# Rows normalised with mean and rstd, moved loads, and a reordered down projection in a fused RWKV block on eight cores

## The edit

- VectorE and GpSimd normalise by subtracting the mean and multiplying by rstd, so the bias is not computed; three unused constants and a wait go with it.
- The loads of the last five jobs (left-over tiles of w_down) are issued by ScalarE instead of SyncE, and the loads of hidden blocks 11 to 13 a little later.
- The reads of s and x for the first four steps wait until all but two jobs are rounded, and those of the other steps until the transposes of the last job have landed.
- FS has twelve buffers, ScalarE runs two more SiLUs between the last jobs, and VectorE takes its first four sums behind the last product and not ahead of it.
- The last 6 matmuls of steps 0 to 7 are split by output column: columns 0 to 383 wait for three row tiles of w_down, columns 384 to 511 for the fourth.

```diff
@@ -432,7 +428,7 @@
         for a in range(2):
             i = 2 * p + a
             eng.tensor_scalar(xn[p % 2][:, D * a:D * (a + 1)], xt[p % 4][:, D * a:D * (a + 1)],
-                              rstd[:, i:i + 1], nbias[:, i:i + 1], OP.mult, OP.add).then_inc(xn_ready, 1)
+                              mean[:, i:i + 1], rstd[:, i:i + 1], OP.subtract, OP.mult).then_inc(xn_ready, 1)
 
     def vec_R():
         def sums_of_tile_1():
@@ -454,12 +450,6 @@
             vec.wait_ge(msq_ready, p + 1)
             vec.scalar_tensor_tensor(var[:, c], pair_stats(1, p), 1.0 / D, msq[:, c], OP.mult,
                                      OP.subtract).then_inc(var_ready, 1)
-
-        def biases(p):
-            c = slice(2 * p, 2 * p + 2)
-            vec.wait_ge(rstd_ready, p + 1)
-            vec.scalar_tensor_tensor(nbias[:, c], pair_stats(0, p), -1.0 / D, rstd[:, c], OP.mult,
-                                     OP.mult).then_inc(nbias_ready, 1)
 
         def inverses(p):
             b = p % 2
@@ -512,8 +502,7 @@
             vec.memset(xnT[:, XW * j:XW * j + OFF], 0.0).then_inc(edge_set, 1)
         sums_of_tile_1()
         moments(0)
-        biases(0)
-        vec.wait_ge(nbias_ready, 1)
+        vec.wait_ge(rstd_ready, 1)
         normalise(vec, 0)
         for p in range(NP):
             if p == 0:
@@ -524,14 +513,10 @@
                 inverses(p)
             else:
                 inverses(p)
-            if p >= 1 and p + 1 < NP:
-                biases(p + 1)
             vec.wait_ge(xnb_cast, 2 * (p + 1))
             scaled(p)
             if p >= 1:
                 tail(p - 1)
-            if p == 0:
-                biases(1)
             if p == 2:
                 vec_consts()
             if p == 5:
@@ -540,7 +525,6 @@
         vec.wait_ge(xnb_cast, 2 * NP)
         for b in range(2):
             vec.wait_ge(xn_turned[b], 16 * NT // 2)
-        vec.wait_ge(const_set, 8)
         difference(0)
         difference(1)
         tail(NP - 1)
@@ -574,7 +558,8 @@
     def pool_R():
         pool_consts()
         for p in range(NP):
-            pool.wait_ge(nbias_ready, p + 1)
+            pool.wait_ge(mean_ready, p + 1)
+            pool.wait_ge(rstd_ready, p + 1)
...
@@ -582,7 +567,7 @@
             for a in range(2):
                 i = 2 * p + a
                 pool.tensor_scalar(xnb[p % 2][:, D * a:D * (a + 1)], xt[p % 4][:, D * a:D * (a + 1)],
-                                   rstd[:, i:i + 1], nbias[:, i:i + 1], OP.mult, OP.add).then_inc(xnb_cast, 1)
+                                   mean[:, i:i + 1], rstd[:, i:i + 1], OP.subtract, OP.mult).then_inc(xnb_cast, 1)
             if 1 <= p <= 2:
                 load_w(p - 1)
 
@@ -952,7 +937,7 @@
     HF = D // 2
     STEPS = [(0, i) for i in range(NT)] + [(1, i) for i in reversed(range(NT))]
     NSTEP = len(STEPS)
-    NSX, NFS = 4, 8
+    NSX, NFS, NOA = 4, 12, 8
     UL = 36
     NA = 18 * 128
 
...
@@ -1036,26 +1026,26 @@
         eng.dma_start(out_h.ap()[128 * i:128 * (i + 1), HF * q:HF * (q + 1)], FS[k % NFS][:, :]
                      ).then_inc(y_out[k % NFS], 16)
 
-    HEADS = {36: (0,), 37: (1, 2), 38: (3, 4), 39: (5, 6), 40: (7, 8), 41: (9,), 42: (10,), 43: (11,)}
-    EVACS = {NJ - 5: 2, NJ - 4: 6}
+    HEADS = {36: (0,), 37: (1, 2), 38: (3, 4), 39: (5, 6), 40: (7, 8), 41: (9,), 42: (10,)}
+    EVACS = {NJ - 5: 2, NJ - 4: 6, NJ - 2: 1, NJ - 1: 1}
+    FIRST_REFILL = NUJ
     OUT_LEAD = 3
-    SUMS_AMID = 4
...
 
     def sp_G():
-        def load(q):
...
@@ -1089,19 +1079,19 @@
                                  transpose=True).then_inc(q_out[q % 3], 16)
 
         sp.wait_ge(k_done, NH)
-        load(0)
-        load(1)
+        load(sp, 0)
+        load(sp, 1)
         sp.wait_ge(v_done, NH)
-        load(2)
+        load(sp, 2)
         sp.wait_ge(r_done, 2 * NCh)
         sp.wait_ge(xqT_out, 16 * NT)
         sp.dma_start(xqT[:, :].rearrange("p (i d) -> p i d", i=NT),
                      xqT_d.ap().rearrange("i p d -> p i d")).then_inc(xqT_in, 16)
         for q in range(NJ):
-            if q + NXB < NJ:
-                load(q + NXB)
+            if q + NXB < NUJ:
+                load(sp, q + NXB)
             store(q)
-        for k in range(NFS, NSTEP):
+        for k in range(NOA, NSTEP):
             out_store(sp, k)
 
     def pool_G():
@@ -1132,7 +1122,10 @@
             pool.wait_ge(s_out[b], 16 * (NT // 2))
         pool.wait_ge(gateup_done, NU)
         pool.wait_ge(hp_ready, 2 * NU)
+        pool.wait_ge(rounded, NJ - 2)
         for k in range(NSTEP):
+            if k >= NSX:
+                landed(pool, NJ - 1)
             s_load(k)
             x_load(k)
 
@@ -1208,6 +1201,10 @@
             act.activation(QU[q % 2][:, 0:NW[q]], XB[q % NXB][:, 0:NW[q]], AF.Identity,
                            bias=nbig[:, 0:1]).then_inc(rounded, 1)
 
+        def refill(q):
+            if FIRST_REFILL <= q + NXB < NJ:
+                load(act, q + NXB)
+
         def move_s(v):
             ps = PS[slot_of[("s", v)] % 2]
             act.wait_ge(s_done, v + 1)
@@ -1233,14 +1230,15 @@
             if q >= NLEAD - 3:
                 silu(q - (NLEAD - 3))
             rounds(q)
+            refill(q)
         for u in range(NU):
             if u + 3 < NU:
                 silu(u + 3)
                 for i in HEADS.get(u + 3, ()):
                     load_head(act, i)
-            elif u < NU - 1:
-                load_head(act, 11 + u + 3 - NU + 1)
             rounds(q_of_unit[u])
+            refill(q_of_unit[u])
+        load_head(act, 11)
         k = 0
         for q in range(NUJ, NJ):
             if q == NUJ:
@@ -1249,15 +1247,18 @@
                 final_silu(k)
                 k += 1
             rounds(q)
+            refill(q)
+            if q < NUJ + 2:
+                load_head(act, 12 + q - NUJ)
             if q >= NJ - 3 and q < NJ - 1:
                 act.wait_ge(rounded, q + 1)
                 load_head(act, 14 + q - (NJ - 3))
-        for j in range(OUT_LEAD):
-            out_store(act, j)
-        for k in range(NFS, NSTEP):
+        j = 0
+        for k in range(k, NSTEP):
+            while k >= NFS and j < min(NOA, k - NFS + OUT_LEAD):
+                out_store(act, j)
+                j += 1
             final_silu(k)
-            if k - NFS + OUT_LEAD < NFS:
-                out_store(act, k - NFS + OUT_LEAD)
 
     def bank(k):
         return PS[k % 8 // 4][:, 512 * (k % 4):512 * (k % 4 + 1)]
@@ -1266,6 +1267,8 @@
         act.wait_ge(down_done, k + 1)
         if k >= NFS:
             act.wait_ge(y_out[k % NFS], 16 * (k // NFS))
+        elif k > 8:
+            act.wait_ge(rounded, NJ - 11 + k)
         act.activation(FS[k % NFS][:, :], bank(k), AF.Silu).then_inc(f_ready, 1)
 
     def final_sum(k):
@@ -1331,15 +1334,12 @@
             inverses(q)
             scaled(q)
             products(q - 1)
-            if q == NJ - 1:
-                for k in range(SUMS_AMID):
-                    final_sum(k)
         products(NJ - 1)
-        for k in range(SUMS_AMID, NSTEP):
+        for k in range(NSTEP):
             final_sum(k)
 
     def pe_D():
-        def down(k, n0, n1):
+        def down(k, n0, n1, c0=0, c1=HF):
             q, i = STEPS[k]
             if k >= 8 and n0 == 0:
                 pe.wait_ge(f_ready, k - 7)
@@ -1348,10 +1348,10 @@
             if n1 == NNC and k < NT:
                 landed(pe, q_of_unit[UL + i // 2])
             for n in range(n0, n1):
-                last = pe.matmul(bank(k), h_block(i, n),
-                                 wdT[:, D * n + HF * q:D * n + HF * (q + 1)],
-                                 start=(n == 0), stop=(n == NNC - 1))
-            if n1 == NNC:
+                last = pe.matmul(bank(k)[:, c0:c1], h_block(i, n),
+                                 wdT[:, D * n + HF * q + c0:D * n + HF * q + c1],
+                                 start=(n == 0), stop=(n == NNC - 1 and c1 == HF))
+            if n1 == NNC and c1 == HF:
                 last.then_inc(down_done, 1)
 
         pe.wait_ge(silu_ready, NU - 1)
@@ -1362,9 +1362,12 @@
                 pe.wait_ge(silu_ready, NU)
                 pe.wait_ge(up_ready, NU)
             down(k, 0, 16)
+        landed(pe, d_job(range(3), NF))
+        for k in range(8):
+            down(k, 16, NNC, 0, 384)
         landed(pe, d_job(range(4), NF))
         for k in range(8):
-            down(k, 16, NNC)
+            down(k, 16, NNC, 384, HF)
         for k in range(8, NSTEP // 2):
             down(k, 0, NNC)
         landed(pe, d_job(range(4, 8), 2048))
@@ -1379,7 +1382,7 @@
     sp_G(); pool_G(); pe_G(); act_G(); vec_G()
     pe_D()
     for b in range(NFS):
-        sp.wait_ge(y_out[b], 16 * (NSTEP // NFS))
+        sp.wait_ge(y_out[b], 16 * len(range(b, NSTEP, NFS)))
     return nc
```

More of the change, by code:

```diff
@@ L81, in build_nc @@
     tmr, tmk, tmv, td, tf, lng, lnb = vecs
-    omt = {w: sb("omt_" + w, [128, NCh]) for w in "rkv"}
     tmx = {"r": tmr, "k": tmk, "v": tmv}
@@ L143, in vec_consts @@
```

(42 more changed lines are left out.)

## The computation

```python
xn = _layernorm(x, axis=-1)                       # (x - m) / sqrt(v + eps)
xr, xk, xv = (xn * mix_w + shifted(xn) * (1 - mix_w) for w in "rkv")
r, k, v = xr @ W_r.T, xk @ W_k.T, xv @ W_v.T
outs = scan(step, ...)                            # WKV recurrence over 2048 tokens
normed = per-head norm of sigmoid(r) * outs, with gamma and beta
s = normed @ W_o.T
def fp4_linear(x, w):                             # both sides: blocks of 16, max-scaled, rounded to E2M1
    return einsum('bsk,nk->bsn', fp4_quant_dequant(x), fp4_quant_dequant(w))
gate, y = fp4_linear(xn, w_gate), fp4_linear(xn, w_up)      # 1024 -> 2816
g = silu(fp4_linear(silu(gate) * y, w_down))                # 2816 -> 1024
return x + s * g
```

## The kernel as it stood

| what | value |
|---|---|
| runs, us | 880.08, 877.17, 897.72 |
| profiled execution, time, us | 880.66 |
| its span on the slowest core, us | 879.5 (cores 867.4 to 879.5) |
| busy: PE, DVE, ACT, POOL, us | 697.2, 766.8, 593.6, 316.0 |
| chain that ended last | DVE 49%, issue 21%, PE 13%, DMA 7%, ACT 5% |
| mean granted TensorE clock, slowest core | 0.967 |

### Its profile

The page is one execution under the profiler, slowest core; times in us unless marked ns, Lnnn a source line. Parts: engine busy times, 40 slices in busy tenths (PEclk is TensorE's granted clock), DMA queues, the critical chain, the costliest instruction groups (busy, mean ns, idle before and its releaser), DMA issues.

```text
span 879.5 us, 10989 instructions; the slowest of 8 cores (867.4 to 879.5 us)
## 1 busy us (share of the span) xinstructions
PE 697.2 (79%) x3266; PEld 322.1 (37%) x3266; DVE 766.8 (87%) x610; ACT 593.6 (67%) x526; POOL 316.0 (36%) x301
## 2 busy tenths in 40 slices
PE   0000097999999437999999999999998895998997
PEld 0000033444444113854444444444443342443443
DVE  5899998799999999899999999999999999973552
ACT  5986987888888735777877777786876663721211
POOL 3844001755554401124434434444433431022430
PEclk9999998999999759899999999999999997999999
DMA  9898333975441975966776768787879999989992
GB/s 207 169 237 180 96 96 87 116 97 72 37 37 18 214 249 155 268 138 145 208 174 159 205 164 214 148 212 168 196 190 257 267 219 261 222 191 221 268 373 88
DMA packets 212187, 154.45 MB, mean 176 GB/s; under 512 B 179600, under 2 KB 179600, under 8 KB 212128
## 3 DMA queue, kind: packets, MB, share of 16 engines
q1 hardware_dynamic: 172112, 99.12, 49.5%
q0 software_dynamic: 36560, 43.10, 22.5%
q10 hardware_dynamic: 3456, 11.54, 3.9%
HBM read 90.27 MB, written 34.60 MB: 142 GB/s over the span
## 4 chain that ended last, share of the span: by engine, by line
DVE 49%; issue 21%; PE 13%; DMA 7%; ACT 5%; SPq 2%; POOL 2%; DVEq 1%; ACTq 0%; POOLq 0%
DVE QO L1311 13%; DVE AM L1286 13%; PE P L1351 7%; DVE RA L1298 5%; PE P L627 5%; DVE GA L785 3%; DMA wdT<-QO 3%; DVE WS L800 2%; DVE RH L773 2%; DVE kmax L382 2%; POOL DK L595 2%; DVE SA L1292 2%; DMA xt<-x 1%; DMA xnT<-xnb 1%; PE P L1181 1%
## 5 line engine op out<-in xcount | busy, mean ns | idle before, releaser
L1181 PE MATMUL P<-wT,xqT 128*128 128x512 bf16 (+1 forms) x1536 | 308.6, 363 | 15.4 <-ACT sE L1227 8.1
L1181 PEld LDWEIGHTS P<-wT,xqT 128*128 128x128 bf16 x1536 | 150.7, 99 | 173.2 <-issue 20.7
L1203 ACT ACTIVATE XB<-XB,big 128x2048 f32<-128x2048 uint16 (+2 forms) x56 | 110.5, 1973 | 53.0 <-DVE XB L1303 53.0
L627 PE MATMUL P<-mix_k,wk 128*128 128x512 bf16 x256 | 59.2, 391 | 109.8 <-DVE mix_k L506 109.8
L1351 PE MATMUL P<-wdT,hh 128*128 128x512 bf16 x576 | 130.9, 381 | 14.5 <-DMA wdT<-QO 13.6
L1303 DVE SCALAR_TENSOR_TENSOR XB<-XB,RA 128x2048 f32<-128x2048 f32 (+2 forms) x56 | 126.2, 2254 | 5.7
L1311 DVE SCALAR_TENSOR_TENSOR QO<-QU,SA 128x2048 bf16<-128x2048 bf16 (+2 forms) x56 | 125.8, 2247 | 3.3 <-ACT QU L1208 3.2
L1286 DVE TENSOR_REDUCE AM<-XB 128x128 f32<-128x2048 f32 (+2 forms) x56 | 125.5, 2241 | 0.3 <-DMA XB<-wd 0.3
L1122 POOL TENSOR_TENSOR XB<-GS,sE 128x768 f32<-128x768 f32 x44 | 80.0, 1818 | 117.0 <-DVE QO L1311 117.0
L1208 ACT ACTIVATE QU<-XB,nbig 128x2048 uint16<-128x2048 f32 (+2 forms) x56 | 110.4, 1972 | 8.2
L1351 PEld LDWEIGHTS P<-wdT,hh 128*128 128x128 bf16 x576 | 56.3, 98 | 83.8 <-issue 17.0
(11 more groups left out here) (121 smaller groups left out, 912.2 us busy)
## 6 DMA issues: line engine op xcount, KB each, us to landing
XB<-wg SPq DMA_DIRECT2D x22, 512.0 KB, 4.5
XB<-wu SPq DMA_DIRECT2D x22, 512.0 KB, 4.3
hqT_d<-HT POOLq DMA_DIRECT2D x36, 256.0 KB, 2.9
hh<-hqT_d ACTq DMA_DIRECT2D x16, 576.0 KB, 5.6
xt<-x SPq DMA_DIRECT2D x16, 512.0 KB, 9.5
s_d<-sR POOLq DMA_DIRECT2D x16, 512.0 KB, 6.3
XB<-wd SPq DMA_DIRECT2D x16, 512.0 KB, 5.2
sL<-s_d POOLq DMA_DIRECT2D x32, 256.0 KB, 8.9
```

Of the source, the lines that this page charges most:

```text
L627: last = pe.matmul(ps[:, p_off + 512 * q:p_off + 512 * (q + 1)], wch[w][c % 2][:, 128 * j:128 * (j + 1)], mix[w][:, S * j + t_off + 512 * ...
L1181: last = pe.matmul(ps[:, 1024 * g + w * a:1024 * g + w * (a + 1)], xqT[:, D * (ti + a) + 128 * j:D * (ti + a) + 128 * (j + 1)], wT[n % 3][ ...
L1203: act.activation(XB[q % NXB][:, 0:NW[q]], XB[q % NXB][:, :].bitcast(U16)[:, 1:2 * NW[q]:2], AF.Identity, bias=big[:, 0:1], scale=UP).then_ ...
```

## Timing with the edit

The kernel became slower: 929.02 us (median of four runs, 922.77 to 942.65) against 878.62 us (876.45 to 897.72) for the kernel before beside it. The profiled execution took 923.32 us; its slowest core has a span of 922.3 us, the eight spans lie between 909.0 and 922.3 us.

What follows compares the result with a forecast made beforehand. The prediction took TensorE's down projection and the transposes feeding it to bound the end. It summed 880 - 14 (down projection) - 2 (VectorE's biases and constants) = 864 us, with a range of 857 to 874 us.

Steps and rivals of the forecast that it cites:

- the first stage counted as 2 us gained: First stage: VectorE, busy without a pause, loses eight biases and the constants; 2 us off the kernel.
- The 2 us for biases and constants: VectorE, first stage: eight biases at 0.15 us, about as much idle time before them, and the constants; 2 us saved.
- The 14 us from the down projection: Down projection: 10 + 4 us standing and about 4 us half clock removed, 2 us added; net 16, counted as 14.
- the standing of TensorE: Down projection: TensorE's two stops for transposes, 10.08 us at 733.7 and about 4 us until 810.85, removed.
- the time at half clock: After each TensorE stop, matmuls at half clock for some 3 us, about 2 us lost each time; about 4 us removed.
- The cost of splitting by column: Down projection: the split adds 48 more, shorter matmuls on TensorE, estimated at 2 us.
- strongest way to no gain: Kernel's end: crowded reads and stores slow the sums to 3.0 us each; they end near 879, kernel about 881 us.
- The range of 857 to 874 us: Whole kernel: range around the predicted 864 us; faster by over 2% 0.41, within 2% 0.56.
- Slower had a chance of 0.03: Whole kernel: chance 0.03 that the change makes it slower, beside 0.41 faster by over 2% and 0.56 within 2%.
- the forecast for the end: Down projection to kernel end: 14 us gained, with the held reads' sums ending near 861 us, just when TensorE ends.

Runs made afterwards that it cites:

- the first round of those eight forms: Kernel before plus a probe ahead of GpSimd's first stage: eight tensor_scalar forms, twice each, on 128x1024 f32; second round 1.19 to 3.79 us per form.

## Review

### Why the prediction was wrong

The main cause first. The kernel got slower by 5.1% (ratio 1.0514) because GpSimd takes 3.8 us for a pass of (subtract, mult) over 128x1024 and 1.2 us for the same pass as (mult, add). There are 30 such passes in the first stage, 77 us more of work; 25 us of it went into time that GpSimd had idle, and the first key matmul moved from 109.1 to 158.8 us. It was shown from both sides: the form alone, put into the kernel before, gave 929.75 us beside 879.85 us; the change with the bias back took 0.9865 of the time before; and the change with a negated mean and (add, mult) brought the passes back to 1.2 us and the key matmul to 107.8 us. With VectorE standing still, GpSimd's (subtract, mult) took 3.79 us and its (mult, add) 1.19 us, so the price is that of the form.

1. **The step that failed: the first stage counted as 2 us gained.** The prediction took 2 us off for the first stage. It looked at what left VectorE (eight biases at 0.15 us) and took the normalising passes, whose operations were swapped, as costing the same. It had no term for GpSimd at all, and no rival. On VectorE the passes do cost the same (0.81 and 1.61 us in either form); on GpSimd they cost three times as much, and GpSimd makes 30 of the 32. With -2 replaced by the +50 measured, the sum would have been 916 us, against 923 us for the profiled execution; of the 7 us left, 4 are the down projection's, told under 3, and 2 the stage between's, where one core alone took 606.2 us and the others 591.9 to 595.8 us. The Trainium skill, GPSIMD Engine Reference, section 4.1 (Engine selection), calls GpSimd with one input "roughly line-rate": for (mult, add) the trace agrees, 1.19 us against 1.21 us in the mean of VectorE's two passes; for (subtract, mult) it does not, at 3.78 us, and the measurement decides.

2. **The 2 us for biases and constants.** With (add, mult) and no bias the key matmuls started at 107.8 us, with the bias put back at 108.9 us: about 1 us, within a spread of 3 us between cores. The sign came out as forecast, though not clear of that spread, and the size was about half of the 2 us. VectorE's waits for rstd fell from 1.9 to 0.8 us, but on the slowest core with (add, mult) it waited 0.9 us for GpSimd's bf16 pass and 0.6 us for ScalarE's sums, which it had not done before: a part of the time saved turned into other waits.

3. **The 14 us from the down projection.** Mechanism right, size too large: the down projection became 10.1 us shorter (165.8 to 155.7 us, mean of the cores), and 10.6 us with the bias back. The term that was mis-sized most is the standing of TensorE. The prediction removed 14 us of it, read from the slowest core, and allowed 2 us to stay; in the mean of the cores TensorE had stood 11.8 us for transfers, and still stood 3.9 us after (from nothing to 7.9 us), so 8 us went and not 12. The other is the time at half clock, counted as 4 us. What is left of the 10.1 us beside the standing is some 2 us, an estimate from these means. On the slowest core before, right behind TensorE's two stops, the granted clock was 0.70 from 744 to 748 us and 0.57 from 811 to 815 us; by these shares 1.2 and 1.7 us were lost there, about 3 us together and not 4.

   A part of the standing that stayed is a new wait, for block 15 of the hidden rows. On core 0 of the kernel after it was issued at 816.03 us and took 12.7 us to land; TensorE was ready for it 6 us behind the issue, stood 6.8 us, and made the next 18 matmuls in 5.68 us instead of 4.05. On the slowest core before it was issued at 771.46 and TensorE came to it at 788.65 us, 17 us later, so that it never showed. Core 0 after, its wait for a transfer from 740 us on, and TensorE's timeline around it:

```profile
PE P L1351 <- DMA hh<-hqT_d: 6.8, 1, 6.8
```

```profile
817.46 4.05 PE L1351 MATMUL P<-wdT,hh 128*128 128x512 bf16 x18
821.56 0.81 PE L1351 MATMUL P<-wdT,HT 128*128 128x512 bf16 x3
829.15 5.68 PE L1351 MATMUL P<-wdT,hh 128*128 128x512 bf16 x18 [6.78 <-DMA hh<-hqT_d]
```

   The cost of splitting by column, put at 2 us, did not show: the 96 split matmuls took 10.2 us where 48 whole ones would have taken 10.7 us.

4. **What the held reads give.** The prediction held the reads of s and x back so that the transposes of w_down would land sooner, and the run without this bears it out: with the reads released and the bias back, the down projection was 7.4 us longer in the mean of the cores (7.4 of the 10.6 us gained there), TensorE waited 9.0 us for transfers and not 3.4, and the kernel was 13 us slower, at the time of before (ratio 1.0015). The other parts of the change at the end leave 3.2 us of the 10.6, together and untested one by one. The prediction's strongest way to no gain, that the sums could not catch up and would end near 879 us and the kernel take 881, did not come: the last sum ends 2.5 us behind TensorE's last matmul, as it had before.

5. **Range and chances.** The range of 857 to 874 us covered errors of the end alone. The kernel with the bias back took 867.96 us in its profiled execution, inside it. Slower had a chance of 0.03, and the one thing named against a gain was the sums; that the forecast for the end came near its size does not mend the step that failed. A swap of operations on an engine that makes 30 passes of it in a stage without slack, and no row for the new form, was an open term and should have had a share of its own.

### What to carry to other kernels

An instruction whose operations change is a new instruction with an unknown price, above all on GpSimd: if no row shows that form on that engine, it is a term with a range and a rival, even where the arithmetic is the same. On GpSimd the rows here say: write a two-step affine pass as a multiplication and an addition, in either order, and turn the sign of the scalar instead of subtracting. At the end of a kernel, transfers that are needed late and issued early can cost more than they save; holding them back until the critical transposes have landed was worth 13 us here.

### What the runs showed of the hardware

- GpSimd's tensor_scalar over 128x1024 f32 with both scalars from SBUF: 1.19 us for (mult, add), (add, mult) and (mult, mult); 3.78 to 3.79 us for (mult, subtract), (subtract, mult) and (add, add); 2.84 us for mult alone and 2.85 us for subtract alone. One operation fewer made the pass 2.4 times as long.
- An output in bf16 mattered little to either form: 1.25 and 1.20 us for (mult, add), 3.81 and 3.78 us for (subtract, mult), bf16 first and f32 second.
- In the first round of those eight forms, while VectorE and the first loads were at work, (mult, subtract) took 4.56 us and (subtract, mult) 4.03 us, which took 3.78 and 3.79 us later, and (add, mult) took 1.44 us for 1.19 us. How much of it is the other engines' traffic and how much a first use is open.
- Why the slow forms are slow no run here shows. The Trainium skill, GPSIMD Engine Reference, section 7 (Performance pitfalls for Q7 kernels), gives 4 cycles per element for a dependent fp32 chain that is not unrolled; by that figure and the 1.2 GHz of the same page's section 1 (Specifications) an estimate for 1024 elements is 3.4 us, near the 3.78 us, but that the slow forms run such a loop was not shown.
